# A four-stage transformer kernel: the first mixture's weights requested during attention, and its ranking interleaved with the shared expert

### What does this kernel compute?

```python
def _L0_ffn_ref(x, gate_w, w1, w3, w2, sw1, sw3, sw2):      # 4 experts, hidden 512, shared hidden 256
    logits = xt @ gate_w.T
    probs = jax.nn.softmax(logits, axis=-1)
    topk_weight, topk_idx = jax.lax.top_k(probs, 2)
    combine = jnp.zeros((T, E)).at[rows, topk_idx].add(topk_weight)
    for e in range(E):
        y = y + combine[:, e:e + 1] * _swiglu(xt, w1[e], w3[e], w2[e])
    y = y + _swiglu(xt, sw1, sw3, sw2)                       # the shared expert
...
x = x + _L0_attn_ref(_layernorm(x), ...)
x = x + _L0_ffn_ref(_layernorm(x), ...)                      # first mixture
x = x + _L1_attn_ref(_layernorm(x), ...)                     # time mixing (RWKV)
x = x + _L1_ffn_ref(_layernorm(x), ...)                      # second mixture: 8 experts, hidden 256, top 2
```

### What does the change do?

Gate, shared-expert and expert weights of the first mixture are requested by the sync engine during attention, into buffers of their own; the expert weights land where the low halves are formed in place. `router_phase` is replaced by `first_front`: all 8 pairs of tiles are normalised and transposed and get their logits first, then the ranking's steps alternate on VectorE with the shared expert's gate products. `rank_phase` becomes a class whose steps can be placed one by one; its one-hot tables get another layout, and all their operands are 16-bit. The steps come in another order (`weigh` last) for both mixtures. Front, experts and time mixing of the first mixture share one block, without barriers between them; time mixing's parameters are requested after the first expert result.

```diff
 def attention_phase(nc, m, A, ctx, k, first_inputs):
...
+        for t, name in ((k.gate, "gateT"), (k.s13, "s13T"), (k.s2, "s2T")):
+            sp.dma_start(t[:], rows_first(name)).then_inc(first_here, 16)
+        for kb in range(KB):
+            sp.dma_start(f32(w13_lo[kb][:]), e_first("w13T", kb)).then_inc(first_here, 16)
+        for hb, part in enumerate(w2_lo):
+            sp.dma_start(f32(part[:]), e_first("w2T", hb)).then_inc(first_here, 16)
+        sp.wait_ge(first_here, 16 * (3 + KB + len(w2_lo)))
...
+class Ranking:
...
+    def lay_out(self, act):
+        act.activation(self.token[:], self.m.token[:], ACT.Copy).then_inc(self.numbered, 1)
+        act.activation(self.numbers[:], self.m.count_up[:].unsqueeze(2).broadcast_to([P, P, 2 * NT]),
+                       ACT.Copy).then_inc(self.numbered, 1)
...
+    def list(self, pe):
+        pe.wait_ge(self.rows_ready, 1)
+        for j in range(2 * NT):
+            last = pe.matmul(self.named_psum, self.row_oh[:, :, j], self.tile_tok[:, :, j],
+                             start=(j == 0), stop=(j == 2 * NT - 1))
...
+    def tables(self):
+        t, dve, NTL = self.t, self.dve, self.v.tiles
+        wide = lambda ap, n: ap[:].unsqueeze(1).broadcast_to([P, n, 2 * NT])
+        dve.wait_ge(t.numbered, 2)
+        dve.tensor_tensor(t.tile_oh[:], wide(t.tile_f, NTL), t.numbers[:, 0:NTL, :], ALU.is_equal).then_inc(t.tiles_known, 1)
+        dve.tensor_tensor(t.row_oh[:], wide(t.row_f, P), t.numbers[:], ALU.is_equal)
+        dve.wait_ge(t.tiles_known, 1)
+        dve.tensor_tensor(t.tile_tok[:], t.tile_oh[:], wide(t.token, NTL), ALU.mult).then_inc(t.rows_ready, 1)
...
+def first_front(nc, m, v, k, ctx, block):
...
+        def up(c):
+            at_least(pe, h_done, c - 1)
+            for j, bank in enumerate((glu(c), lin(c))):
+                for hb in range(HSB):
+                    col = j * HS + hb * P
+                    for kb in range(KB):
+                        last = pe.matmul(bank[:, hb * S * P:(hb + 1) * S * P], k.s13[:, kb, col:col + P], xt[:, c, kb, :],
+                                         start=(kb == 0), stop=(kb == KB - 1))
+            last.then_inc(up_done, 1)
...
+        turn(0)
+        turn(1)
+        gates(0)
+        up(0)
+        for b in range(2, B):
+            turn(b)
+            gates(b - 1)
+        gates(B - 1)
+        up(1)
+        down(0)
+        up(2)
+        down(1)
+        rank.count(pe)
+        for c in range(2, 5):
+            up(c + 1)
+            down(c)
+        rank.list(pe)
+        for c in range(5, B - 1):
+            up(c + 1)
+            down(c)
+        down(B - 1)
...
+        take_x(0)
+        take_high(0)
+        take_x(1)
+        take_high(1)
+        take_high(2)
+        tanh(0)
+        for b in range(2, B):
+            take_x(b)
+            take_high(b + 1)
+        tanh(1)
+        rank.lay_out(act)
+        tanh(2)
+        rank.exponentials(act)
+        take_high(9)
+        tanh(3)
+        take_high(10)
+        take_high(11)
+        tanh(4)
+        rank.negate(act)
+        for c in range(5, B):
+            tanh(c)
...
+        for b in range(B):
+            norm(b)
+        for n in range(3):
+            take_low(dve, n)
+        gated(0)
+        for n in range(3, 8):
+            take_low(dve, n)
+        dve.wait_ge(logits_in, B)
+        dve.tensor_copy(k.logits[:], m.banks[:, 2, 0:NT * E].rearrange("p (t e) -> p e t", e=E)).then_inc(logits_ready, 1)
+        dve.wait_ge(logits_ready, 1)
+        steps = rank.Steps(dve)
+        steps.choose(0)
+        gated(1)
+        add(0)
+        steps.choose(1)
+        steps.pair()
+        gated(2)
+        add(1)
+        steps.place()
+        gated(3)
+        add(2)
+        steps.positions()
+        gated(4)
+        add(3)
+        steps.tables()
+        gated(5)
+        add(4)
+        steps.experts()
+        steps.rows()
+        gated(6)
+        add(5)
+        steps.weigh()
+        for n in range(8, 12):
+            take_low(dve, n)
+        gated(7)
+        add(6)
+        add(7)
...
 def expert_phase(nc, m, v, k, ctx, block, A, r):
...
-        if not r:
-            pool.wait_ge(*k.rows_known)
-            pool.wait_ge(k.stored, k.all_stored)
+        pool.wait_ge(*k.rows_known)
+        pool.wait_ge(k.stored, k.all_stored)
...
+            sp.wait_ge(y_done, 1)
             for i, n in enumerate("kvr"):
...
+def first_layer(nc, m, v, k, weights, all_inputs, later_inputs, later_v, kept):
+
+    with phase(nc) as scope:
+        k.weights[0] = weight_part(nc, v, "hi", weights, "right")
+        block = scope.enter_context(nc.Block())
+        with ExitStack() as front:
+            first_front(nc, m, v, k, front, block)
+        r = rwkv_memory(nc, scope)
+        with ExitStack() as buffers:
+            expert_phase(nc, m, v, k, buffers, block, all_inputs, r)
```

More of the change, by code:

```diff
@@ L123, in attention_phase @@
     x_first = [sem(f"x{b}_here") for b in range(2)]
+    first_here = sem("first_here")
     own, early = m.banks[:, 0, :], m.banks[:, 1, :]
@@ L281, in _ @@
         sp.dma_start(w_stage[:], A["L0_attn_W"].rearrange("(k p) n -> p k n", p=P)).then_inc(w_here, 16)
+        sp.wait_ge(x_rest, 16)
+        sp.wait_ge(w_here, 32)
+        w13_lo, w2_lo = k.weights[1]
+        rows_first = lambda name: first_inputs[name].rearrange("(k p) n -> p k n", p=P)
+        e_first = lambda name, j: first_inputs[name].rearrange("e (k p) n -> p e k n", p=P)[:, :, j, :]
+        for t, name in ((k.gate, "gateT"), (k.s13, "s13T"), (k.s2, "s2T")):
[5 more added lines that the diff above has]
+        sp.wait_ge(first_here, 16 * (3 + KB + len(w2_lo)))
     @block.tensor
@@ L957, in second_router, with weight_units @@
[L957 to L967 removed]
+def weight_units(v, k):
@@ L985, in second_router, with __init__, clear, exponentials @@
     k.take_low = take_low
+    return parts, take_low
+class Ranking:
+    def __init__(self, nc, m, v, k, ctx):
+        E, NTL = v.experts, v.tiles
+        I32, F16 = mybir.dt.int32, mybir.dt.float16
+        sb = lambda name, shape, dt=F32: ctx.enter_context(nc.sbuf_tensor(f"{v.tag}k_{name}", shape, dt))
+        sem = lambda name: nc.alloc_semaphore(f"{v.tag}k_{name}")
+        self.m, self.v, self.k = m, v, k
+        self.mx, self.oh, self.eq, self.imin = sb("mx", [P, 2, NT]), sb("oh", [P, 2, E, NT]), sb("eq", [P, E, NT]), sb("imin", [P, NT])
+        self.lg2, self.both, self.ex = (sb(n, [P, E, NT]) for n in ("lg2", "both", "ex"))
+        self.diff, self.ex2, self.total = (sb(n, [P, NT]) for n in ("diff", "ex2", "total"))
+        self.count_of, self.before, self.upto_here, self.full, self.rank, self.picked = (
+            sb(n, [P, E, NT]) for n in ("count", "before", "upto_here", "full", "rank", "picked"))
+        self.zeros = sb("zeros", [P, E * NT])
+        self.ne, self.group_end, self.base, self.groups_of = (sb(n, [P, E]) for n in ("ne", "group_end", "base", "groups_of"))
+        self.posf, self.pos_i = sb("posf", [P, 2, NT]), sb("pos_i", [P, 2, NT], I32)
+        self.tile_i, self.row_i = sb("tile_i", [P, 2 * NT], I32), sb("row_i", [P, 2 * NT], I32)
+        self.tile_f, self.row_f, self.token = (sb(n, [P, 2 * NT], F16) for n in ("tile_f", "row_f", "token"))
+        self.numbers, self.row_oh = sb("numbers", [P, P, 2 * NT], F16), sb("row_oh", [P, P, 2 * NT], F16)
+        self.tile_oh, self.tile_tok = sb("tile_oh", [P, NTL, 2 * NT], F16), sb("tile_tok", [P, NTL, 2 * NT], F16)
+        self.tile_plane = sb("tile_plane", [P, NTL, NT], F16)
+        self.passed, self.ef = sb("passed", [P, NTL, E]), sb("ef", [P, NTL])
+        self.unused, self.neg_spare = sb("unused", [P, NTL]), sb("neg_spare", [P, NTL])
+        (self.step, self.exponentials_done, self.picks, self.ranked, self.rows_ready, self.counted, self.named, self.planed,
+         self.zeros_ready, self.tiles_known, self.first_plane, self.numbered) = (
+            sem(n) for n in "step exponentials_done picks ranked rows_ready counted named planed "
+            "zeros_ready tiles_known first_plane numbered".split())
+        self.upto_psum, self.count_psum = m.banks[:, 0, 0:E * NT], m.banks[:, 1, 0:E * NT]
+        self.named_psum, self.plane_psum = m.banks[:, 2, 0:NTL], m.banks[:, 0, 0:NTL]
+    def clear(self, pool):
+        pool.memset(self.zeros[:], 0.0).then_inc(self.zeros_ready, 1)
+    def lay_out(self, act):
+        act.activation(self.token[:], self.m.token[:], ACT.Copy).then_inc(self.numbered, 1)
+        act.activation(self.numbers[:], self.m.count_up[:].unsqueeze(2).broadcast_to([P, P, 2 * NT]),
+                       ACT.Copy).then_inc(self.numbered, 1)
+    def exponentials(self, act):
+        act.wait_ge(self.picks, 1)
+        act.activation(self.ex[:], self.eq[:], ACT.Exp).then_inc(self.exponentials_done, 1)
+        act.activation(self.ex2[:], self.diff[:], ACT.Exp).then_inc(self.exponentials_done, 1)
+    def negate(self, act):
+        act.wait_ge(self.tiles_known, 1)
```

(254 more changed lines are left out.)

371 lines of the change are left out of this document (16 added, 355 removed).

### What does the profiler show before the change?

How to read it: one execution, slowest core, us unless ns; L and a number is a source line. 1 busy time by engine, 2 the same in 40 slices (tenths; PEclk the granted TensorE clock), 3 DMA queues, 4 the chain that set the end, 5 groups by cost and what they waited for, 6 DMA issues and landing times. The chain is left out here.

```text
span 820.6 us, 13838 instructions
## 1 busy us (share of the span) xinstructions
PE 656.0 (80%) x4281; PEld 537.4 (65%) x4281; DVE 542.3 (66%) x1106; ACT 341.0 (42%) x740; POOL 343.5 (42%) x320
## 2 busy tenths in 40 slices
PE   4889999749943999999992989999849159798870
PEld 3556665438832888888882878888749147677660
DVE  4578889626674555544441688998957957666656
ACT  1567777414411333333334645555307014334430
POOL 6887765000004343344225365554420066656440
PEclk9799999959985999999996999999965569999995
DMA  4000000044503111111106830000002022222219
GB/s 129 1 2 1 2 2 2 2 156 111 184 0 92 51 59 59 52 54 59 39 27 203 306 128 1 1 0 2 0 6 98 0 65 78 84 79 84 66 53 307
DMA packets 37216, 54.22 MB, mean 66 GB/s; under 512 B 6676, under 2 KB 28950, under 8 KB 37014
## 3 DMA queue, kind: packets, MB, share of 16 engines
q1 hardware_dynamic: 27864, 31.78, 11.9%
q0 software_dynamic: 7104, 19.41, 7.5%
q10 hardware_dynamic: 2176, 2.10, 0.8%
HBM read 37.28 MB, written 15.99 MB: 65 GB/s over the span
## 5 line engine op out<-in xcount | busy, mean ns | idle before, releaser
L1707 PE MATMUL banks<-r_xt,r_w_mixed 128*128 128x256 f32 x384 | 87.1, 387 | 1.4 <-ACT r_xt L1776 1.4
L1707 PEld LDWEIGHTS banks<-r_xt,r_w_mixed 128*128 128x128 f32 x384 | 73.6, 193 | 12.5 <-ACT r_xt L1776 2.1
L1418 DVE SCALAR_TENSOR_TENSOR f0x_s<-f0x_th,banks 128x512 f32<-128x512 f32 x35 | 24.1, 689 | 83.0 <-ACT f0x_th L1379 61.8
L1285 POOL DMA_INDIRECT f_y<-f0x_yout,f_slot_of x35 | 34.5, 986 | 98.5 <-ACT f0x_yout L1395 98.5
L1266 POOL DMA_INDIRECT f1x_xg<-f_xn,f_token_of x39 | 41.3, 1060 | 55.9 <-DVE f_slot_of L1205 42.9
L1285 POOL DMA_INDIRECT f_y<-f1x_yout,f_slot_of x39 | 39.0, 1001 | 47.3 <-ACT f1x_yout L1395 41.8
L560 DVE TENSOR_REDUCE a_ssum<-a_e 128x6 f32<-128x1536 f32 x32 | 56.0, 1749 | 2.7 <-ACT a_e L446 2.5
L1379 ACT ACTIVATE f0x_th<-banks 128x512 f32<-128x512 f32 x35 | 20.9, 598 | 86.9 <-PE banks L1330 86.9
L1330 PE MATMUL banks<-f_w_hi,f0x_xt_hi 128*128 x140 | 56.2, 401 | 0.2 <-issue 0.2
L1330 PE MATMUL banks<-f_w_hi,f0x_xt_lo 128*128 x140 | 55.8, 399 | 0.0
L1330 PE MATMUL banks<-f_w_lo,f0x_xt_hi 128*128 x140 | 55.4, 396 | 0.0
(11 more groups left out here) (338 smaller groups left out, 1901.5 us busy)
## 6 DMA issues: line engine op xcount, KB each, us to landing
f0r_stage<-in_f_w13T SPq DMA_DIRECT2D x4, 1024.0 KB
r_y<-f_y SPq DMA_DIRECT2D x16, 256.0 KB, 4.7
f_w_lo<-in_f_w13T SPq DMA_DIRECT2D x2, 2048.0 KB, 11.2
f0r_stage<-in_f_w2T SPq DMA_DIRECT2D x4, 512.0 KB
f_xn<-f0r_xn SPq DMA_DIRECT2D x8, 256.0 KB, 5.3
f_b<-in_f_b SPq DMA_DIRECT2D x1, 2048.0 KB, 11.0
f_w_lo<-in_f_w2T SPq DMA_DIRECT2D x2, 1024.0 KB, 11.6
f_xn<-f1r_xn SPq DMA_DIRECT2D x8, 256.0 KB
```

The source lines that it names most:

```text
L1285: pool.indirect_dma_start(k.y_dram, bass.IndirectOffsetOnAxis(ap=k.slot_of[:, done:done + 1], axis=0), yout[:, done % YB, :], None).then_i ...
L1418: dve.scalar_tensor_tensor(out=s1[:, t % 2, :], in0=th[:, t % 2, :], scalar=1.0, in1=glu_part, op0=ALU.add, op1=ALU.mult).then_inc(s1_done, 1)
L1707: last = pe.matmul(bank(1 + kind)[:, eb * T:(eb + 1) * T], r.w_mixed[:, kind, j // KB, j % KB, eb * P:(eb + 1) * P], xt[:, b % 2, j % KB, ...
```

### What were the times without the change?

| quantity | value |
|---|---|
| time, median of 3 runs | 819.89 us (817.67 to 820.06) |
| time of the profiled execution | 822.27 us |
| span of the profiled execution | 820.6 us |
| mean granted TensorE clock | 0.891 |
| TensorE busy | 656.0 us (80%) |
| VectorE busy | 542.3 us (66%) |
| ScalarE busy | 341.0 us (42%) |
| GpSimd busy | 343.5 us (42%) |
| DMA traffic | 54.22 MB, 66 GB/s on average |

### What happened to the run time?

Change in run time: -2.6%.

| quantity | before | after |
|---|---|---|
| time, median | 819.97 us (8 runs, 817.67 to 821.6) | 798.67 us (8 runs, 795.59 to 800.71) |
| ratio after / before | | 0.9739, 95% interval 0.9718 to 0.9759 |
| time of the profiled execution | 822.27 us | 799.14 us |
| span of the profiled execution | 820.6 us | 797.1 us |
| mean granted TensorE clock | 0.891 | 0.902 |

The account below looks back on a forecast made before the run. The prediction took TensorE to bound the stage before the first expert product, with 59 us of work against VectorE's 51. Its terms summed to 820 - 25 - 2 - 3 = 790 us, between 780 and 802.

Parts of the forecast that it names:

- the main mechanism: First mixture's front: TensorE starts earlier with weights present, ranking lies under the products; first expert product some 25 us earlier.
- TensorE becomes the bound of the front: First mixture, before the experts: TensorE's 59 us exceed VectorE's 51 us; first expert product near 237 instead of 261.8 us.
- the guessed 5 us: First mixture's front: an estimated 5 us of TensorE waits at hand-overs.
- The 59 us: First mixture's front: TensorE's work before the first expert product, 56.3 + 2.7 us.
- The first expert tile finds the high clock: First mixture's first expert tile: its first product, 0.79 us against a mean of 0.40, should run faster; 2 us saved.
- The second mixture gains 3 us by halved comparisons and later weighting: Second mixture's ranking: 16-bit operands halve the 4.42 us comparison, weighting moves behind the row lists; together 3 us.
- The rival: First mixture's front: gaps bring TensorE's clock to 0.50, 59 us become about 98, kernel near 828 us; slower: chance 0.04.

Follow-up runs that it names:

- the fourth: The changed kernel with VectorE's last four low halves formed right after the row lists instead of ahead of the last gate product: 790.92 us, ratio 0.9673.

### Why was the prediction right, and where its terms were off?

The forecast was 790 us, in a range from 780 to 802; measured were 798.67 us. The direction, the main mechanism and the range held. The gain was forecast as 30 us and came out as 21.3 us.

**The main cause** of the measured gain is that ranking no longer has a stretch of its own. Before, it held the path for 19 us on VectorE (busy for 16.4 of them) while TensorE did 2.7 us of work; now its steps lie between the shared expert's gate products. With ranking run after all products again, and VectorE's last weight conversions moved under the products, the kernel took 813.74 instead of 798.67 us, and the front (the stretch from the first normalisation of the first mixture to its first expert product) grew from 71.1 to 85.7 us. Moving the conversions alone shortens the front, to 68.6 us, so that the interleaving itself is worth 17.1 us there (85.7 against 68.6) rather than 14.6. The early weight requests are the smaller part: with only these undone the front grew by 4.0 us, to 75.2 us. With both undone it took 88.5 us, against 91.5 us before the change; those last 3.0 us belong to the single block, the 16-bit tables, the order of steps and the weights' own buffers together, and were not split further.

Term by term:

- *TensorE becomes the bound of the front, with 59 us of work, 5 us of waits and 2 us to turn the first gathered tile: 25 us less.* The bound was named rightly, and what it stands on came true: TensorE's idle time in the front fell by 25.6 us, from 30.6 to 5.1 us. That the waits came to the guessed 5 us is luck, for 3.23 us of them are one wait that the forecast didn't see (next point). The term that was mis-sized is the work: in the whole front it rose from 60.9 to 66.1 us. The 59 us were read from a kernel whose clock was high through most of these products; in the new order it fell twice amid them. The first time TensorE had been busy with transposes and 4-column logit products for 8.81 of 9 us (178 to 187 us, granted clock 0.99); the clock fell to 0.50 while the last of them ran, and the next 16 gate products took 6.05 us instead of 3.62; the second time it had just been through the small products that form the ranking's row lists, and they took 5.22 us. The lists themselves grew from 1.8 to 4.0 us, at a higher clock than before. So the front became 20.4 us shorter, not 25.
- *The first expert tile finds the high clock: 2 us.* This step failed. Its first product took 0.79 us as before. Until 4 us before it, TensorE had stood idle for 3.23 us, ahead of the shared expert's last down product and behind four conversions of weights that VectorE ran first, and the granted clock was 0.60 from 240.5 to 246 us. When these conversions were moved to where VectorE was waiting anyway, the wait was 1.16 us, the clock stayed at 1.00, the first product took 0.49 us, and the time from the first product to the first expert result fell from 13.7 to 11.7 us, the 2 us of the forecast. So the interleaving was rightly judged, but the order of VectorE's last steps was read without asking who waits for them.
- *The second mixture gains 3 us by halved comparisons and later weighting.* It gained 5.0 us up to its first expert product, and mostly by something else. The comparison was halved (4.42 to 2.28 us), but the lists grew by 2.3 us, and the row lists were known only 1.8 us earlier. The other 3.2 us come from the gathers behind them, which are told below. That this surplus of 2 us made up for part of what the front lacks is luck.
- *Not in the sum at all:* the first mixture's expert phase became slower, 161.4 instead of 159.7 us from its first to its last result. Nearly every tile took 4.89 instead of 4.83 us, with TensorE busy without a gap at a granted clock of 1.00 in both kernels. In all four variants of the changed kernel the phase took 161.3 or 161.4 us, so it comes from something that they share, such as the place of the weights in SBUF or the single block; that was not tried. The stretch from there to the second mixture was 1.2 us longer in this profile; in three variants that leave it untouched it took 179.2 to 179.4 us as here, and in the fourth 175.3 us. What sets it is open.
- *The rival: the clock stays at 0.50 through the front, which gives 828 us* (its own terms add up to 829). It came true for parts only: the granted clock was 1.00 from 195 to 220 us and from 226.5 to 233 us, about 0.6 in the first 9 us and from 188.9 to 195 us.

### What carries over to other kernels?

Take the work that keeps one engine alone on the path and lay it between work that another engine is bound by; the price to put on it is the bound engine's own work at the clock that the new order grants, not at the old one. Then look at the last step of the interleaved sequence: whatever an in-order engine still has ahead of the operation that the bound engine waits for is paid in full, and here once more in the clock of the products behind it. A transfer made earlier is worth the wait that it ends, and what the clock loses by that wait, here 4 us of 21.

### What did the runs show of the hardware?

**A gather's issue slows beside VectorE.** GpSimd issues a gather in 0.95 us as a rule. In the kernel before, the first two gathers of the second mixture took about twice as long, while VectorE formed low halves, subtractions with two SBUF inputs:

```profile
656.88 3.50 DVE L983 TENSOR_TENSOR f_w_lo<-f_w_lo,f_w_hi 128x1024 fp32r<-128x1024 f32 x3 [0.23 <-DVE f_slot_of L1205]
656.92 2.12 POOL L1266 DMA_INDIRECT f1x_xg<-f_xn,f_token_of  x1 [42.92 <-DVE f_slot_of L1205]
659.35 1.86 POOL L1266 DMA_INDIRECT f1x_xg<-f_xn,f_token_of  x1 [0.30 <-issue]
661.51 0.95 POOL L1266 DMA_INDIRECT f1x_xg<-f_xn,f_token_of  x1 [0.30 <-issue]
```

In the changed kernel the weighting lies between, so that the first gather is nearly through (1.06 us) when the subtractions begin; the second and the third, which run beside them, take 1.35 and 1.96 us, and the next one takes 0.95 us again:

```profile
639.66 1.96 POOL L1309 DMA_INDIRECT f1x_xg<-f_xn,f_token_of  x1 [0.30 <-issue]
641.92 0.95 POOL L1309 DMA_INDIRECT f1x_xg<-f_xn,f_token_of  x1 [0.30 <-issue]
```

In the variant with the conversions moved next to the first mixture's gathers, the first two of those took 2.06 and 1.68 us, against 1.24 and 0.95 us without. The first two issues of the second mixture were shorter by 1.6 us together, which is half of the 3.2 us above; the other half is that the second tile's transposes began 1.8 instead of 3.4 us after the end of its gather's issue, and why is open. The Trainium skill ("SBUF — State Buffer", section "Who interferes with whom") says that a probe saw no stall of DMA from `tensor_tensor`, and infers that it takes only the read side of the ports that VectorE and GpSimd share, while making descriptors needs the write side. These rows differ from that, and the measurement decides; which port is behind it, no run here shows.

**16-bit operands halve a comparison.** With all operands in 16 bits and the repeated one laid out so that its last step is one, 4096 elements per partition took 2.28 us instead of 4.42. The Trainium skill ("VectorE: DVE Perf Modes", section "What auto-detection actually checks") says that the faster mode of this kind wants every tensor in 16 bits with a step of one; the trace agrees, though type and step changed together here.

**The layout that is good for VectorE cost TensorE.** Loading 32 one-hot weight tiles took 1.03 us in the first mixture before, where a tile's columns lay side by side, and 2.63 us after, where they lie 32 elements apart. The first was at a granted clock of 0.50 and the second at 1.00; in the second mixture, at 0.50, the spread form took 2.62 us, so the faster clock did not help it. The moving operand's columns were spread in the same change, so the rows don't tell the two apart.
